# Rotary attention in 32x32 score tiles with masked output weights, in a six-stage transformer kernel on one Trainium2 core

## The edit

Only the rotary attention changes. The scores of a group become sixteen matmuls over 32 rows each (four heads), in 32x32 tiles of the array, into four banks; so the keys are spread to four heads instead of sixteen, with one GpSimd instruction a group instead of four. The normalization of the attention and the sums of the rotation move from VectorE to GpSimd. ScalarE copies the mixed values to SBUF, and the choice of the own head moves into four masked copies of the output weights: four accumulating matmuls of 128 columns a group, in place of the mask, the sum and one 512-column matmul a chunk. One projection matmul and one rotation half are done in every group, six and five groups ahead. The transpose of a group's attention comes one group later in VectorE's order. There is one score buffer of four banks where there were two of one bank; the mix has one bank instead of two, and the projections one instead of two. TensorE's steps over the chunks are written out instead of looped.

```diff
@@ -1807,7 +1807,6 @@
         xn = sb("xn", [P, TOK])
         w = sb("w", [P, 6, D])
         turn = sb("turn", [P, 4, S])
-        own_head = sb("own_head", [P, RH])
         own_batch = sb("own_batch", [P, 4])
         own_quarter = sb("own_quarter", [P, 4])
         out_b = sb("out_b", [P, 1])
@@ -1815,7 +1814,7 @@
         part = [sb(f"part{u}", [P, BPC, S]) for u in range(2)]
         qT = [sb(f"qT{p}", [P, CH]) for p in range(2)]
         kT = [sb(f"kT{p}", [P, CH]) for p in range(2)]
-        spread = [sb(f"spread{u}", [P, 4, RH, S]) for u in range(2)]
+        spread = [sb(f"spread{u}", [P, 4, 4, S]) for u in range(2)]
         big = [sb(f"big{u}", [P, RH]) for u in range(2)]
         less = [sb(f"less{u}", [P, RH, S]) for u in range(2)]
         total = [sb(f"total{u}", [P, RH]) for u in range(2)]
@@ -1823,8 +1822,8 @@
         attn = [sb(f"attn{u}", [P, RH * S]) for u in range(2)]
         attnT = [sb(f"attnT{u}", [P, RH * S]) for u in range(2)]
         vals = [sb(f"vals{u}", [P, 4, D]) for u in range(2)]
-        own = [sb(f"own{u}", [P, 4, S, 4]) for u in range(2)]
-        oT = sb("oT", [P, CH])
+        mixs = [sb(f"mixs{u}", [P, 4, 4, S]) for u in range(2)]
+        own_w = sb("own_w", [P, 4, D])
 
         loaded = sem("r_loaded")
         bias_prod = sem("r_bias_prod")
@@ -1845,8 +1844,8 @@
         v_ready = sem("r_v_ready")
         vals_ready = sem("r_vals_ready")
         mix_ready = sem("r_mix_ready")
-        own_ready = sem("r_own_ready")
-        o_ready = sem("r_o_ready")
+        mixs_ready = sem("r_mixs_ready")
+        own_w_ready = sem("r_own_w_ready")
         y_ready = sem("r_y_ready")
         y_added = sem("r_y_added")
         Q = 4
@@ -1859,204 +1858,238 @@
         def load_weights(sp):
             sp.dma_start(w[:, :, :], d["r_w"]).then_inc(loaded, 16)
             sp.dma_start(turn[:, :, :], d["r_turn"]).then_inc(loaded, 16)
-            sp.dma_start(own_head[:, :], d["r_own_head"]).then_inc(loaded, 16)
             sp.dma_start(own_batch[:, :], d["r_own_batch"]).then_inc(loaded, 16)
             sp.dma_start(own_quarter[:, :], d["r_own_quarter"]).then_inc(loaded, 16)
 
         layer_norm(core, "r_ln", xT, xn, 1e-5, beside=load_weights)
+        score_banks, mix_bank, v_bank = core.all_banks[:, 0:4, 0:P], banks[4], banks[5]
+        proj_bank, y_bank = banks[6], banks[7]
+        BEFORE = 5
         block = ctx.enter_context(nc.Block())
+
+        def item(c, q, ahead):
+
+            return c + (q + ahead) // Q, (q + ahead) % Q
 
         @block.gpsimd
         def _(pool):
-            pool.wait_ge(loaded, 80)
+            pool.wait_ge(loaded, 64)
+
+            def spread_keys(c, p, q):
+                at_least(pool, score_ready, c * Q + q - 1)
+                pool.wait_ge(turned_ready, 2 * c + 1)
+                k = kT[p][:, q * P:(q + 1) * P].rearrange("p (b t) -> p b t", b=4).unsqueeze(2).to_broadcast([P, 4, 4, S])
+                m = own_quarter[:, :].unsqueeze(1).unsqueeze(3).to_broadcast([P, 4, 4, S])
+                pool.tensor_tensor(spread[q % 2][:, :, :, :], k, m, ALU.mult).then_inc(spread_ready, 1)
+
+            def turn_sum(c, p, which):
+
+                pool.wait_ge(part_ready, 4 * c + 4 - 2 * which)
+                if which == 0:
+                    at_least(pool, score_ready, 4 * c - 4)
+                dst = (qT, kT)[which][p]
+                pool.tensor_tensor(dst[:, :].rearrange("p (b s) -> p b s", s=S), part[0][:, :, :], part[1][:, :, :],
+                                   ALU.add).then_inc(turned_ready, 1)
 
             def step(c, p):
-                pool.wait_ge(turned_ready, 2 * c + 1)
                 for q in range(Q):
-                    at_least(pool, score_ready, c * Q + q - 1)
-                    for j in range(4):
-                        k = kT[p][:, (4 * q + j) * S:(4 * q + j + 1) * S].unsqueeze(1).to_broadcast([P, RH, S])
-                        m = own_head[:, :].unsqueeze(2).to_broadcast([P, RH, S])
-                        pool.tensor_tensor(spread[q % 2][:, j, :, :], k, m, ALU.mult).then_inc(spread_ready, 1)
-
+                    n = c * Q + q
+                    if q < 2:
+                        spread_keys(c, p, q + 2)
+                    elif inside(c + 1, NCH):
+                        spread_keys(c + 1, 1 - p, q - 2)
+                    if q % 2 == 0 and inside(c + 1, NCH):
+                        turn_sum(c + 1, 1 - p, 1 - q // 2)
+                    at_least(pool, attnT_ready, n - 1)
+                    pool.wait_ge(rtotal_ready, n + 1)
+                    pool.tensor_tensor(attn[q % 2][:, :].rearrange("p (h t) -> p h t", t=S), less[q % 2][:, :, :],
+                                       rtotal[q % 2][:, :].unsqueeze(2).to_broadcast([P, RH, S]),
+                                       ALU.mult).then_inc(attn_ready, 1)
+
+            turn_sum(0, 0, 1)
+            spread_keys(0, 0, 0)
+            spread_keys(0, 0, 1)
+            turn_sum(0, 0, 0)
             run_steps(pool, step, NCH, 2)
 
         @block.tensor
         def _(pe):
-            pe.wait_ge(loaded, 80)
-            pe.matmul(banks[7][:, 0:1], w[:, 5, :], core.vec("r_bv"), start=True, stop=True).then_inc(bias_prod, 1)
-
-            def project(c, which):
-
-                at_least(pe, turned_ready, 2 * c + 1 - which)
-                for half in range(2):
-                    last = pe.matmul(banks[5 + half][:, :], w[:, 2 * which + half, :], xn[:, bass.ds(c * CH, CH)],
-                                     start=True, stop=True)
-                last.then_inc(proj_ready, 1)
+            pe.wait_ge(loaded, 64)
+            pe.matmul(y_bank[:, 0:1], w[:, 5, :], core.vec("r_bv"), start=True, stop=True).then_inc(bias_prod, 1)
+
+            def project(c, kind):
+                at_least(pe, part_ready, 4 * c + kind)
+                pe.matmul(proj_bank[:, :], w[:, (2 + kind) % 4, :], xn[:, bass.ds(c * CH, CH)],
+                          start=True, stop=True).then_inc(proj_ready, 1)
 
             def values(c, p):
                 pe.wait_ge(xt_ready, c + 1)
                 at_least(pe, vals_ready, c * Q)
                 for q in range(Q):
-                    last = pe.matmul(banks[4][:, q * P:(q + 1) * P], xt[p][:, q * P:(q + 1) * P], w[:, 4, :],
+                    last = pe.matmul(v_bank[:, q * P:(q + 1) * P], xt[p][:, q * P:(q + 1) * P], w[:, 4, :],
                                      start=True, stop=True)
                 last.then_inc(v_ready, 1)
 
             def scores(c, p, q):
                 n = c * Q + q
-                at_least(pe, less_ready, n - 1)
+                at_least(pe, less_ready, n)
                 if q == 0:
                     pe.wait_ge(turned_ready, 2 * c + 2)
+                pe.wait_ge(spread_ready, n + 1)
                 for j in range(4):
-                    pe.wait_ge(spread_ready, 4 * n + j + 1)
-                    last = pe.matmul(banks[q % 2][j * S:(j + 1) * S, :], qT[p][:, (4 * q + j) * S:(4 * q + j + 1) * S],
-                                     spread[q % 2][:, j, :, :].rearrange("p h t -> p (h t)"), start=True, stop=True)
+                    for g in range(4):
+                        rows = slice(g * S, (g + 1) * S)
+                        last = pe.matmul(score_banks[j * S:(j + 1) * S, g, :],
+                                         qT[p][rows, (4 * q + j) * S:(4 * q + j + 1) * S],
+                                         spread[q % 2][rows, j, :, :].rearrange("p h t -> p (h t)"),
+                                         start=True, stop=True)
                 last.then_inc(score_ready, 1)
 
             def mix(c, q):
                 n = c * Q + q
                 pe.wait_ge(attnT_ready, n + 1)
                 pe.wait_ge(vals_ready, n + 1)
+                at_least(pe, mixs_ready, n)
                 for j in range(4):
                     for g in range(4):
-                        last = pe.matmul(banks[2 + q % 2][g * S:(g + 1) * S, j * P:(j + 1) * P],
+                        last = pe.matmul(mix_bank[g * S:(g + 1) * S, j * P:(j + 1) * P],
                                          vals[q % 2][:, j, g * S:(g + 1) * S], attnT[q % 2][:, g * P:(g + 1) * P],
                                          start=True, stop=True)
                 last.then_inc(mix_ready, 1)
 
-            def output(c):
-                pe.wait_ge(o_ready, c * Q + Q)
-                pe.wait_ge(bias_ready, 1)
-                at_least(pe, y_added, c)
-                pe.matmul(banks[7][:, :], w[:, 5, :], oT[:, :], start=True, stop=True).then_inc(y_ready, 1)
+            def output(c, q):
+                pe.wait_ge(mixs_ready, c * Q + q + 1)
+                if q == 0:
+                    at_least(pe, y_added, c)
+                for h in range(4):
+                    last = pe.matmul(y_bank[:, q * P:(q + 1) * P], own_w[:, h, :],
+                                     mixs[q % 2][:, h, :, :].rearrange("p b s -> p (b s)"), start=(h == 0), stop=(h == 3))
+                last.then_inc(y_ready, 1)
 
```

(154 more changed lines are left out.)

## What the kernel has to compute

```python
x = x + _L1_attn_ref(_layernorm(x, axis=-1), Wq, bq, Wk, bk, Wv, bv, Wo, bo)

def _L1_attn_ref(x, Wq, bq, Wk, bk, Wv, bv, Wo, bo):   # HEADS = 16, HEAD_DIM = 8
    def proj(W, b):
        y = jnp.einsum('bsd,ed->bse', x, W) + b
        return y.reshape(B, S, HEADS, HEAD_DIM).transpose(0, 2, 1, 3)
    q, k, v = proj(Wq, bq), proj(Wk, bk), proj(Wv, bv)
    cos, sin = _rope_cos_sin(S, HEAD_DIM)
    q = _apply_rope(q, cos, sin) * HEAD_DIM ** (-0.5)
    k = _apply_rope(k, cos, sin)
    attn = jax.nn.softmax(jnp.einsum('bhsd,bhtd->bhst', q, k), axis=-1)
    out = jnp.einsum('bhst,bhtd->bhsd', attn, v)
    out = out.transpose(0, 2, 1, 3).reshape(B, S, HIDDEN)
    return jnp.einsum('bsd,ed->bse', out, Wo) + bo
```

## Where the time went without the edit

| | before |
|---|---|
| median of 3 runs | 2927.72 us (2922.83 to 2932.64) |
| profiled execution: time / span | 2928.32 us / 2926.5 us |
| mean granted TensorE clock | 0.928 |
| the attention loop of this stage | 2579.4 to about 2823 us |
| first scores (L1912) / last output projection (L1931) | 2586.2 us / 2821.7 us |
| other VectorE operations of the loop, busy us x count | L2049 transpose 22.8 x32; L2032 less 22.1 x32; L2016 reduce to oT 21.9 x32; L2041 total 21.6 x32; L2030 maximum 21.3 x32; L1994 rotation halves 20.6 x30; L2001 rotation sums 9.9 x8 and 5.4 x7; L2043 reciprocal 8.1 x32; L2022 residual 3.0 x4 and 3.0 x4 |
| ScalarE in the loop | L1970 masked values 36.0 x128; L1964 exponential 20.2 x32; L1959 copy 2.5 x4 and 1.9 x3 |
| TensorE, output projection L1931 | 10.4 us, x16 instructions for 8 matmuls |
| TensorE weight loads of the mix, L1922 | 34.8 us x1024 |
| TensorE, the other projection matmuls, L1893 | 23.2 us x28 |
| TensorE, linear attention's 64x64 tiles, L926 | 149.8 us x8192, 64x65 |

### Profiler output for the unedited kernel

The page is one execution under the profiler, slowest core; times in us unless marked ns, Lnnn a source line. Parts: engine busy times, 40 slices in busy tenths (PEclk is TensorE's granted clock), DMA queues, the critical chain, the costliest instruction groups (busy, mean ns, idle before and its releaser), DMA issues. The chain is left out here.

```text
span 2926.5 us, 81409 instructions
## 1 busy us (share of the span) xinstructions
PE 2560.6 (87%) x31767; PEld 1898.7 (65%) x31767; DVE 1769.6 (60%) x4548; ACT 1243.4 (42%) x3704; POOL 692.5 (24%) x1487
## 2 busy tenths in 40 slices
PE   6999999989999999999999988848887888766668
PEld 4888888844348999999999972325555555423224
DVE  2777777748864444444444425637777777579954
ACT  2777777740003222232232222246666665332236
POOL 1666666610000000000000000032222222056620
PEclk7999999999999999999999997959999989877879
DMA  2111111132000000000000010011111110000000
GB/s 73 33 30 30 32 31 30 31 145 59 1 6 7 9 14 9 14 8 9 14 8 9 12 40 0 8 41 32 31 32 29 31 30 17 8 1 1 0 8 29
DMA packets 87033, 69.64 MB, mean 24 GB/s; under 512 B 5065, under 2 KB 84433, under 8 KB 85713
## 3 DMA queue, kind: packets, MB, share of 16 engines
q1 hardware_dynamic: 86736, 65.34, 7.3%
HBM read 56.93 MB, written 8.26 MB: 22 GB/s over the span
## 5 line engine op out<-in xcount | busy, mean ns | idle before, releaser
L965 ACT COPY a_v_sb<-banks 128x512 f32<-128x512 f32 x256 | 169.0, 660 | 546.9 <-PE banks L892 546.9
L981 DVE SCALAR_TENSOR_TENSOR a_q_sb<-banks,a_ks_sb 128x512 f32<-128x512 f32 x256 | 177.0, 692 | 267.2 <-PE banks L892 267.2
L892 PE MATMUL banks<-a_xnc_sb,xT_sb 128*64 128x128 f32 x4096 | 269.9, 274 | 7.3 <-DMA a_xnc_sb<-a_xn 6.7
L892 PE MATMUL banks<-a_xnc_sb,a_wv_sb 128*64 128x128 f32 x4096 | 268.6, 273 | 0.0
L935 PE MATMUL banks<-a_out_sb,a_wo_sb 64*128 64x128 f32 x4096 | 261.2, 278 | 0.9 <-DVE a_xc_sb L1002 0.9
L935 PEld LDWEIGHTS banks<-a_out_sb,a_wo_sb 64*128 64x128 f32 x4096 | 238.1, 188 | 9.2 <-DVE a_out_sb L991 1.0
L892 PEld LDWEIGHTS banks<-a_xnc_sb,xT_sb 128*64 128x64 f32 x4096 | 233.6, 138 | 10.0 <-issue 8.3
L1071 POOL COPY e_share_sb<-e_weight_sb 128x32 f32<-128x32 f32 (+1 forms) x8 | 1.6, 211 | 989.5 <-SPq L1026 922.3
L892 PEld LDWEIGHTS banks<-a_xnc_sb,a_wv_sb 128*64 128x64 f32 x4096 | 233.9, 137 | 0.0
L769 PE MATMUL banks<-a_xn_sb,a_wk_sb 128*64 128x512 f32 x1024 | 221.7, 596 | 2.4 <-PEq L96 2.4
L786 DVE SCALAR_TENSOR_TENSOR a_acc_sb<-banks,a_acc_sb 128x512 f32<-128x512 f32 x248 | 171.6, 692 | 41.9 <-PE banks L769 41.9
(11 more groups left out here) (281 smaller groups left out, 5403.3 us busy)
## 6 DMA issues: line engine op xcount, KB each, us to landing
x_raw_sb<-ctx SPq DMA_DIRECT2D x128, 128.0 KB, 2.1
s_raw_sb<-ctx SPq DMA_DIRECT2D x128, 86.0 KB
s_raw_sb<-ctx SPq DMA_DIRECT2D x128, 42.5 KB
a_wo_sb<-a_wo SPq DMA_DIRECT2D x2, 2048.0 KB, 31.9
xT_sb<-xT SPq DMA_DIRECT2D x1, 2048.0 KB, 7.7
a_wk_sb<-a_wk SPq DMA_DIRECT2D x1, 2048.0 KB, 9.2
a_x<-xT_sb SPq DMA_DIRECT2D x1, 2048.0 KB, 13.7
a_xn<-a_xn_sb SPq DMA_DIRECT2D x1, 2048.0 KB, 8.2
```

What stands on the lines that cost most here:

```text
L892: last = pe.matmul(bank[r * LD:(r + 1) * LD, i * LN:(i + 1) * LN], w[:, h * LD:(h + 1) * LD], xnc[k][:, r, :], start=True, stop=True)
L965: act.copy(v[:, :, g * HB:(g + 1) * HB], v_bank[g % 2][:, :].rearrange("p (h n) -> p n h", n=LN)).then_inc(v_kept, 1)
L981: dve.scalar_tensor_tensor(q[:, :, g * HB:(g + 1) * HB], q_bank[g % 2][:, :].rearrange("p (h n) -> p n h", n=LN), 0.0, sums, ALU.max, ALU. ...
```

## A guess before measuring

The prediction took TensorE to bound the changed loop at 5.1 us a group, about 163 us, 74 us less than before. With 3 us given back in the prologue, 2927.7 - 74 + 3 gave about 2857 us, between 2825 and 2892.

## Measured

Faster: a run takes 3.7% less time than it did.

The changed kernel takes 2819.69 us (median of 4 runs, 2818.61 to 2821.22) against 2927.35 us before (2922.83 to 2932.64): 107.7 us less, a ratio of 0.9631, 95% interval 0.9617 to 0.9645.

A forecast was written before the change was run, and what follows sets the result against it.

The forecast's parts named there:

- VectorE bound before: Rotary attention loop before: VectorE sets the pace, busy 37.39 us of a 40 us window.
- 101.8 us of work leave it: VectorE in the loop: head choice, normalization and rotation sums leave, 101.8 of some 224 us; about 122 us stay.
- GpSimd and ScalarE, at 2.9 and 2.6 us a group, will not bound: Loop after the change: GpSimd about 2.9 us a group, ScalarE 2.6 with a 0.65 us copy added; neither sets the pace.
- TensorE will bound after the change: Loop after the change: TensorE sets the pace at 5.1 us a group, against 3.8 for VectorE.
- TensorE's term: Loop after the change: 5.1 us a group, about 163 us, 74 us less, with some waits between engines inside.
- The clock: TensorE's loop work: about 200 us at clock 0.79, 160 us if a nearly full TensorE brings it to 1.0.
- The output: Output on TensorE: 128 matmuls of the values' shape, about 55 us in place of 10.4.
- The scores: Scores on TensorE: 1024 small instructions like the mix's, 30 to 38 us against 38.2 before.
- The prologue: Before the loop: the one-bank chain of projection and rotation gives 3 us back.
- The strongest rival: Score tiles sharing columns but not rows do not overlap: 4.5 us a group, about 2975 us; slower given 0.03.

## Review

### Why the prediction had the direction right and the time 37 us too high

**The main cause of the gain.** Before, VectorE set the pace of the rotary attention's loop: in a steady stretch it was busy 37.4 of 40 us, and it had 226.4 us of work in the stage. The change left it 124.1 us, and the loop fell from 236.6 to 129.2 us, by 107.4 us; the kernel's time fell by 107.7. The two loops, first the kernel before (busy us of TensorE, its weight loads, VectorE, ScalarE and GpSimd, then granted clock and DMA):

```profile
2586.20:2822.80 236.60, 149.68 (x1416) 72.56 (x1416) 212.66 (x306) 56.75 (x167) 136.26 (x122) 0.76 0.00 1
```

```profile
2586.80:2716.00 129.20, 117.62 (x2421) 83.32 (x2420) 111.84 (x195) 74.93 (x199) 80.80 (x76) 0.97 0.01 3
```

Put back one at a time, the head choice on VectorE made the kernel 55.4 us slower (49.7 in the loop), and the normalization on VectorE 21.1 us slower (17.0 in the loop). These are measured causes. The sums of the rotation, 16.0 us before, were not put back alone, and neither were the later place of the transpose and the projections spread over all groups. A better order alone could not have given the gain: VectorE idled 24 us of the old loop's 236.6, and some 13 us of its work were waiting behind GpSimd (last section), while 107.4 us went. The narrow score tiles matter because they free GpSimd for this: with scores over all 128 rows and four spreads a group the kernel took 2880.2 us, with GpSimd busy 40.0 of 40 us. Writing TensorE's steps out, done alone in the old kernel, gave a ratio of 1.0013.

**That VectorE bound before, and that 101.8 us of work leave it: right.** Measured, 102.3 us left.

**That GpSimd and ScalarE, at 2.9 and 2.6 us a group, will not bound: right.** GpSimd is at 26 to 28 us of 40 and ScalarE at 24.

**That TensorE will bound after the change: right, but only just.** With three of the four output matmuls left out, 21.4 us less work, the loop fell from 129.2 to 123.3 us; with 13 us less of VectorE's maximum it fell to 128.0 only. From group to group that is 3.87 us, 3.70 with one output matmul of four, and 3.84 with the shorter maximum. So TensorE's limit is near 3.8 us and VectorE's near 3.7: the two engines are matched, and the forecast, which had VectorE at 3.8 and TensorE alone far above it at 5.1, did not see that. Each of these loops is from one trace.

**TensorE's term, 5.1 us a group and 163 us for the loop: the step that failed.** The loop took 129.2 us, with TensorE busy 117.6 us. The mechanism was right and the size off, in four pieces.

- The clock. The forecast set 200 us of work at a clock of 0.79 against 160 us at 1.0 and took 163, close to the fuller clock. It is 1.00 in the steady loop and 0.97 over the whole loop, so this was a small part, 5 us with the waits that the forecast held in it. The timeline of the kernel before has one group's mix (L1922) and projections (L1893) at the low level (granted clock 0.50 from 2661 to 2667 us) and a later mix at the high one (1.00 at 2676 us); the one after has a whole group at the high one (1.00 from 2632 to 2637 us). The columns are start, duration, engine and line:

```profile
2661.25 1.93 PE L1922 MATMUL banks<-r_attnT_sb,r_vals_sb 128*32 128x128 f32 x32 [6.06 <-DVE r_attnT_sb L2049]
...
2663.11 3.78 PE L1893 MATMUL banks<-r_xn_sb,r_w_sb 128*128 x4
...
2675.96 1.08 PE L1922 MATMUL banks<-r_attnT_sb,r_vals_sb 128*32 128x128 f32 x32 [1.98 <-DVE r_attnT_sb L2049]
```

```profile
2632.10 0.50 PE L1942 MATMUL banks<-r_spread_sb,r_qT_sb 32*32 32x128 f32 x32
...
2632.95 1.08 PE L1955 MATMUL banks<-r_attnT_sb,r_vals_sb 128*32 128x128 f32 x32 [0.35 <-DVE r_attnT_sb L2056]
...
2633.97 1.12 PE L1922 MATMUL banks<-r_xn_sb,r_w_sb 128*128 128x512 f32 x2
...
2634.93 1.05 PE L1965 MATMUL banks<-r_mixs_sb,r_own_w_sb 128*128 128x128 f32 x8
...
2635.91 0.50 PE L1942 MATMUL banks<-r_spread_sb,r_qT_sb 32*32 32x128 f32 x32
```

  The 16 mix matmuls take 1.93 us at the low level and 1.08 at the high one, in both kernels; two projections take 3.78 at the low level, 1.89 each, and one 1.12 at the high one. A group of the kernel after is 0.50 us of scores (L1942), 1.08 of mix (L1955), 1.12 of projection (L1922) and 1.05 of output (L1965), and 3.8 us from one score to the next.
- The output. Four matmuls of 128 columns were sized from the values' 13.7 us for 32, or 43 us at full clock. They took 34.5 us, 1.05 us a group in the steady loop. 9 us.
- The scores. They were sized nearer to the mix, 30 to 38 us, or 27 at full clock; they took 16.8 us. 10 us. The forecast named the row that would have given this, the linear attention's 64x64 tiles at 18 ns an instruction: 1024 of them are 18.7 us. It went above that towards the mix, whose column tiles took 46 ns an instruction. Measured were 16.4 ns. Sixteen 32x32 tiles take 0.50 us where sixteen 128x32 ones of the same 128 columns take 1.08.
- The prologue. Its projections, six of the 32, run one by one before the first scores; they took 10.8 us there. The sum held all the projections that it counted, 49.9 us or 39 at full clock, in the loop; 31.1 us of projections were there. 8 us. The prologue's own surcharge was put at 3 us and measured at 4.0.

These 27 us, the 5 us between 163 and 200 x 0.79, and 3 us on mix and values are 35 us; the loop came out 34 us shorter than 163, since TensorE's idle time (11.6 us) and the overlap of its rows (127.8 us in sum, 117.6 busy) nearly cancel. The rest of the miss of 37 us is in unchanged code (3.4 us less ahead of the stage and 2.0 behind it in the traces), less the 1 us by which the prologue's surcharge was put too low.

**The strongest rival, that tiles of the same columns and other rows do not overlap and scores cost 4.5 us a group: wrong.** Sixteen took 0.50 us. (Its own sum was also off: 5.1 - 1.1 + 4.5 is 8.5 us a group and not 8.9.) The Trainium skill's page "TensorEngine Tiling (Array Packing)", section "Key Properties", says that different tiles can load weights and multiply in parallel. The trace agrees, with 32 instructions in 0.50 us where a single one lasts 0.29 on the mean.

### What to carry to other kernels

When an engine is 93% busy, sum what a change takes from it and from the engine that comes next, each at the clock that the new loop will have: take that from rows at the fuller level (here the trace before already had a mix of 1.08 us beside those of 1.93) and not from the mean of both, and keep the prologue's work out of the loop's sum. A rearrangement on one engine can be worth its price on another: narrow score tiles saved TensorE 20 us but were worth 50 us of the loop, since they took three of four spreads from GpSimd and made room for VectorE's work. After such a change look at all engines again: VectorE and TensorE now stand within some 0.2 us a group, and taking work from one alone gave 1.2 or 5.9 us of a possible 13 or 21.

### What the runs showed of the hardware that was not expected

A VectorE multiplication of two SBUF tensors and GpSimd's hold each other up. In the timeline of the kernel before, VectorE's normalization (L2045) takes 1.53 and 1.51 us while GpSimd spreads keys (L1880):

```profile
2588.24 4.06 POOL L1880 TENSOR_TENSOR r_spread_sb<-r_kT_sb,r_own_head_sb 128x512 f32<-128x512 f32 x4 [0.19 <-PE banks L1912]
...
2591.31 1.53 DVE L2045 TENSOR_TENSOR r_attn_sb<-r_less_sb,r_rtotal_sb 128x512 f32<-128x512 f32 x1
...
2593.93 6.60 POOL L1880 TENSOR_TENSOR r_spread_sb<-r_kT_sb,r_own_head_sb 128x512 f32<-128x512 f32 x6 [1.63 <-PE banks L1912]
...
2599.56 1.51 DVE L2045 TENSOR_TENSOR r_attn_sb<-r_less_sb,r_rtotal_sb 128x512 f32<-128x512 f32 x1
```

At the end of the loop, with GpSimd idle, the same instruction takes 0.69 us:

```profile
2815.35 0.69 DVE L2045 TENSOR_TENSOR r_attn_sb<-r_less_sb,r_rtotal_sb 128x512 f32<-128x512 f32 x1
```

Of the loop's 32 normalizations, the 16 with no GpSimd instruction beside them all took 0.69 us. Of the 16 beside a spread, nine started less than 0.1 us after the spread had started and took 1.51 to 1.53 us, six started 0.8 us after it and took 0.79 to 0.80, and one took 0.69. The fifteen slow ones end about 0.55 us after the spread that was already running, and a next spread that began during one took 1.49 to 1.50 us instead of 1.04: whichever came later was held up. Above 0.69 us each, the 32 normalizations and the 16 sums of the rotation, which also add two SBUF tensors, cost some 13 us. Over the loop the spreads averaged 1152 ns and the normalization 945 ns. After, with the normalization on GpSimd, a spread takes 1040 ns and nothing on VectorE has two large SBUF inputs. With the normalization alone put back on VectorE, spreads went to 1249 ns and the normalization to 830. The Trainium skill's page "GPSIMD Engine Reference", section "Specifications", says that GpSimd's SBUF interfaces are shared with VectorE and that there is contention where VectorE's instruction has two SBUF inputs. The traces agree, with 0.69 us alone and up to 1.53 beside a spread. So moving such an operation to GpSimd costs 1.05 us against 0.69 for the operation itself, but removes the pair that collided.

TensorE's granted clock stayed at 1.00 in windows where it was busy only 31.2 of 40 us, with three output matmuls left out, and 33.0 of 40 with the normalization on VectorE, while it was 0.96 at 33.1 of 40 with the wide scores, 0.87 at 26.8 of 40 with the head choice on VectorE and 0.79 at 27.4 of 40 in the kernel before. So the busy share of a window does not give its clock by itself.
